# Start of a two-layer macaron kernel: first loads in another order with semaphores of their own, waits between the passes of the first product, first tile rounded ahead of the weights of k

## The chip, the cores and the metric

The kernel runs on all 8 cores of one Trainium2 chip. Every core runs the same program on its own two of the 16 sequences, without talking to the others. The metric is the device time in microseconds of the slowest core. In this text PE is TensorE (PEld its weight loads), DVE is VectorE, ACT is ScalarE, POOL is GpSimd, and SP is SyncE, which here issues all transfers.

## What is computed

The input x is 16 x 512 x 128. A feed-forward block (half weight), a gated recurrence, and the same feed-forward block again are added to it, each on its layer-normalised input. The block is two transformer layers:

```python
x = x + 0.5 * ffn(layernorm(x))
x = x + recurrence(layernorm(x))
x = x + 0.5 * ffn(layernorm(x))

def layer(x, wqkv, qs, ksc, wo, lg, lb, w1, b1, w2, b2):   # twice in ffn
    h = shift_token(x)                    # half of the features from the token before
    q, k, v = split(h @ wqkv, 3)          # 8 heads of 64
    q, k = l2norm(q) * qs, l2norm(k) * ksc
    q, k = rotary_xpos(q, k)
    x = x + local_attention(q, k, v) @ wo # windows of 64, each sees itself and the one before
    h = layernorm(shift_token(x)) * lg + lb
    a, g = split(h @ w1 + b1, 2)
    return x + (a * gelu(g)) @ w2 + b2
```

## The kernel before

**Tiling.** A tile is 128 tokens of both sequences of a core: four tiles, two calls of the block, two layers. A *pair* is one tile in one layer of one call (16 of them), a *unit* is one sequence of a pair (32). `hT` is the shifted, transposed input of a pair, from `Y`, which holds the transposed, normalised x.

**Two-part numbers.** The product with wqkv (`times_wqkv`, lines 496 to 501) is made of three passes into one PSUM bank. Input and weights are rounded to a narrower format (`hT`, `wqkv_hi`), and the remainders are kept (`hT_lo`, `wqkv_lo`). The passes are hi x hi (line 499), hT_lo x wqkv_hi (line 500) and hT x wqkv_lo (line 501). Each unit has three such products: q and k (`qk`), and v (`values`), 96 in all.

**Order.** Nothing is scheduled by a compiler. The tables `PE_AT`, `ACT_AT`, `POOL_AT` and `DVE_AT` give every stage a place number on its engine, and `in_order` sorts by it. Every engine works strictly through its list; semaphores tie the lists together. Loads are issued by SP in the order in which they are written (lines 445 to 462).

**The start.** The steps that the change and the prediction speak of are:

- `y_stats`, `y_aggr` (DVE), `y_std` (POOL), `y_norm` (DVE, gives `yn`), `y0_T` (PE, transposes `yn` with the identity in `cst`), `copy_y0` (ACT, fills `Y`): the first layer norm of a tile. DVE and POOL statistics need only the tile.
- `hi` (ACT, line 698) rounds `Y` to `hT`; `lo` (POOL, line 869) takes the remainder `hT_lo`.
- `round_wq`, `round_wk`, `round_wv` (ACT) round one third of wqkv each as it lands (`load_w[n]`); `rest_wq`, `rest_wk` (POOL) and `rest_wv` (DVE) take the remainders.
- `least_a` (DVE), `exp_of_a` (ACT), `softplus` (DVE): softplus of one parameter column in `small`, a chain of one-column operations in which each waits for the one before. Its result is needed only by the recurrence, much later.
- `half_bias` (ACT) scales two columns of `small`; `rope_0` (DVE) multiplies the rotary table of tile 0 by columns of `small`.
- `squares` (ACT) reads q and k from PSUM; `rope_of` (DVE, line 973) then makes the two rotary products of each; `rotate` (POOL, line 878) adds them.
- `bias_of_w1` (PE, line 641) is the first that waits for `load_2`, the last loads.

`small` has 275 columns: norm weights, biases and the parameter column in the first 19, then 256 columns of q and k scales. Its load and the load of the identity count on one semaphore, `load_c`, and whoever needs either waits for both (32). `qk` waits for `po_lo` (hT_lo is there) and for `set_lo` (the remainders of the weights) ahead of the first pass, so all three passes start together.

Of the kernel before, what the change touches and what calls it, by code (L numbers as in the profile page):

```python
# [23 lines left out]
LAYERS = 2  # L24
# [60 lines left out]
    PAIR: dict(hi="5 12 16 33 65 89 104 121 177 185 219 232 239 266 286 302",  # L85
# [28 lines left out]
    PAIR: dict(lo="3 9 12 28 52 71 81 93 125 130 153 161 167 187 202 215",  # L114
# [4 lines left out]
    ONCE: dict(rest_wq="1",  # L119
# [37 lines left out]
    ONCE: dict(least_a="3",  # L157
# [121 lines left out]
def build(nc, x_in, wqkv_in, wo_in, w1_in, w2_in, gate_in, small_in, consts, out):  # L279
    with ExitStack() as ctx:  # L280
# [152 lines left out]
        def _(sp):  # L433
# [253 lines left out]
        def _(act):  # L687
# [574 lines left out]
```

## Time and profile before

| what | us |
|---|---|
| median of 3 runs | 399.06 (398.65 to 399.24) |
| the profiled execution's own time | 399.27 |
| its span, first to last instruction on the slowest core (core 5) | 397.5 |
| spans of the other cores | 393.8 to 396.6 |
| busy PE / DVE / ACT / POOL on core 5 | 359.1 / 332.4 / 266.6 / 256.8 |

The rows of the trace are of the slowest core, and their times count from its first instruction. A row of the timeline gives start and duration; what stands in brackets is the time the engine was idle before, and what ended it. 1.8 us of the profiled execution's time lie outside the span.

### The profile page before, as it was taken

To read this page: it belongs to the slowest core of one execution; us is meant where nothing else is said; L and a number is where in the kernel's file an instruction comes from. 1 tells how busy PE (TensorE), PEld (TensorE's weight loads), DVE (VectorE), ACT (ScalarE), POOL (GpSimd) and SP (SyncE) were. 2 spreads that over 40 slices of the span, in tenths; PEclk is the share of its full clock that TensorE was granted. 3 is DMA by queue.
4 is the path that set the end of the run, shared out by engine and by line. 5 is a ranking of instruction groups with operands and counts; after the bars stand their busy time and mean duration, and the time that the engine had idled before them with its cause. 6 is when DMAs were issued, how large, how long until landed. Compare 5 with 4: busy or idle time off the path is not lost.

```text
span 397.5 us, 11009 instructions; the slowest of 8 cores (393.8 to 397.5 us)
## 1 busy us (share of the span) xinstructions
PE 359.1 (90%) x3672; PEld 293.0 (74%) x3672; DVE 332.4 (84%) x1197; ACT 266.6 (67%) x550; POOL 256.8 (65%) x383
## 2 busy tenths in 40 slices
PE   0777899999999999999888688899999999999996
PEld 0556777888788788887666476677888778878874
DVE  3998999989778798969799989999989999967532
ACT  3365465948876985689579865776866976674621
POOL 4579889869665675924356764788776877854210
PEclk9988899999999999999899969999999999999999
DMA  6941010010110210000021100200100220110000
GB/s 168 305 135 29 19 39 2 15 29 15 29 28 2 57 29 15 2 13 2 2 49 25 36 3 2 56 14 15 30 2 2 56 52 6 36 36 2 2 13 26
DMA packets 8871, 13.91 MB, mean 35 GB/s; under 512 B 1264, under 2 KB 3952, under 8 KB 8816
## 3 DMA queue, kind: packets, MB, share of 16 engines
q1 hardware_dynamic: 8816, 13.21, 13.2%
q8 instruction: 30, 0.49, 0.5%
q14 instruction: 25, 0.20, 0.2%
HBM read 5.23 MB, written 0.52 MB: 14 GB/s over the span
## 4 chain that ended last, share of the span: by engine, by line
PE 53%; DVE 23%; issue 11%; ACT 6%; POOL 4%; DMA 2%; DVEq 1%; SPq 1%; ACTq 0%; POOLq 0%
PE banks L523 13%; PE banks L609 7%; PE banks L589 6%; PE banks L573 6%; DVE rsin L973 4%; PE banks L550 4%; DVE rot L973 4%; PE banks L499 4%; DVE ss L980 3%; DVE S L994 3%; PE banks L500 3%; PE banks L501 3%; PE banks L634 3%; POOL S L900 2%; ACT sq L710 2%
## 5 line engine op out<-in xcount | busy, mean ns | idle before, releaser
L878 POOL TENSOR_TENSOR rot<-rot,rsin 128x512 f32<-128x512 f32 x64 | 81.0, 1281 | 19.6 <-DVE rsin L973 19.4
L900 POOL TENSOR_TENSOR S<-S,mn 128x512 f32<-128x512 f32 x64 | 68.0, 1071 | 14.8 <-DVE mn L994 13.9
L994 DVE CUSTOM_DVE_ANT_0 S<-banks,cst,rn 128x128 f32<-128x128 f32 x256 | 72.3, 347 | 5.1 <-issue 3.7
L499 PE MATMUL banks<-wqkv_hi,hT 128*128 128x512 f32 x96 | 44.8, 466 | 7.8 <-POOL hT_lo L871 4.0
L973 DVE TENSOR_TENSOR rot<-banks,rope 128x512 f32<-128x512 f32 x64 | 43.6, 681 | 8.8 <-ACT sq L710 8.6
L746 ACT ACTIVATE PT<-banks 128x512 f32<-128x512 f32 x64 | 37.0, 597 | 20.6 <-PE banks L523 17.1
L710 ACT ACTIVATE sq<-banks 128x512 f32<-128x512 f32 x64 | 35.7, 599 | 19.8 <-PE banks L501 11.7
L695 ACT ACT_TABLE_LOAD x35 | 44.9, 1283 | 4.6 <-POOL Va L866 3.1
L609 PE MATMUL banks<-mT,w 128*128 128x256 f32 (+1 forms) x192 | 45.0, 383 | 1.6 <-ACT mT L689 1.6
L523 PE MATMUL banks<-cst,S 128*128 128x128 f32 x256 | 39.5, 285 | 6.8 <-POOL S L900 4.2
L973 DVE TENSOR_TENSOR rsin<-banks,rope 128x512 f32<-128x512 f32 x64 | 43.5, 680 | 0.0
L609 PEld LDWEIGHTS banks<-mT,w 128*128 128x128 f32 (+1 forms) x192 | 32.8, 178 | 9.7 <-ACT mT L689 2.2
L501 PE MATMUL banks<-wqkv_lo,hT 128*128 128x512 f32 x96 | 39.7, 414 | 0.0
L500 PE MATMUL banks<-wqkv_hi,hT_lo 128*128 128x512 f32 x96 | 39.6, 413 | 0.0
L573 PEld LDWEIGHTS banks<-Va,PT 128*64 128x64 f32 x512 | 33.9, 142 | 7.0 <-issue 5.3
L523 PE MATMUL banks<-cst,rot 128*128 128x128 f32 x256 | 38.8, 276 | 0.3 <-DVE rsin L973 0.3
L573 PE MATMUL banks<-Vb,PT 128*64 128x65 f32 x512 | 38.8, 230 | 0.0
L573 PE MATMUL banks<-Va,PT 128*64 128x65 f32 x512 | 38.8, 230 | 0.0
L980 DVE TENSOR_REDUCE ss<-sq 128x16 f32<-128x1024 f32 x32 | 38.7, 1210 | 0.1
L523 PEld LDWEIGHTS banks<-cst,S 128*128 128x128 f32 x256 | 30.3, 146 | 11.4 <-POOL S L900 5.8
L550 PE MATMUL banks<-KT,QT 64*64 64x128 f32 x512 | 36.0, 280 | 0.0
L551 PE MATMUL banks<-KT,QT 64*64 64x128 f32 x512 | 36.0, 280 | 0.0
(134 smaller groups left out, 855.6 us busy)
## 6 DMA issues: line engine op xcount, KB each, us to landing
Va<-Vb SPq DMA_DIRECT2D x56, 130.0 KB, 2.3
w_in<-in_wqkv SPq DMA_DIRECT2D x3, 256.0 KB, 6.5
w_in<-in_wqkv SPq DMA_DIRECT2D x1, 768.0 KB, 11.8
w<-in_w SPq DMA_DIRECT2D x2, 341.0 KB, 8.0
xs<-in_x SPq DMA_DIRECT2D x4, 128.0 KB, 7.1
wo<-in_wo SPq DMA_DIRECT2D x1, 512.0 KB, 6.4
rope<-in_consts SPq DMA_DIRECT2D x1, 512.0 KB, 11.6
out<-xs SPq DMA_DIRECT2D x4, 128.0 KB, 1.8
```

Source lines behind the costliest of these rows:

```text
L499: pe.matmul(o, hi, wqkv_hi[:, u.layer, cols], start=True, stop=False)
L500: pe.matmul(o, lo, wqkv_hi[:, u.layer, cols], start=False, stop=False)
L501: return pe.matmul(o, hi, wqkv_lo[:, u.layer, cols], start=False, stop=True)
L523: m = pe.transpose(banks[bank][:, P * c:P * (c + 1)], chunk, ident)
L550: pe.matmul(o[0:64], q[:, 0:64], ka, start=True, stop=True)
L573: m = pe.matmul(banks[bank][keys, (DH + 1) * h:(DH + 1) * (h + 1)], PT[:, u.par, half, h, keys], v[:, u.seq, u.tile, 4 * half + h, :], sta ...
L609: m = pe.matmul(banks[bank][0:rows, WIDE * n:WIDE * (n + 1)], w1[:, p.layer, HID * n + first:HID * n + first + rows], mT[:, p.par, :], sta ...
L878: pool.tensor_tensor(c4[:, heads], c4[:, heads], s4[:, heads, 1::-1, :], ALU.add).then_inc(po_add, 1)
L900: pool.tensor_tensor(s4, s4, least, ALU.subtract).then_inc(po_S, 1)
L973: m = dve.tensor_tensor(buf[:, u.par, 512 * n:512 * (n + 1)].rearrange("p (h d) -> p h d", d=DH), q3, table, ALU.mult)
L980: dve.tensor_reduce(ss[:, u.par], sq[:].rearrange("p (h d) -> p h d", d=DH), AX.X, ALU.add)\
L994: m = dve.tensor_tensor_reduce(S[:, u.par, half, h % 4, :], banks[bank_of("scores", u.n, e)][:, P * j:P * (j + 1)], mask, rn[:, u.n % 4, h ...
```

## The change

The change concerns the order of work at the start and the waits of the product with wqkv.

1. **Loads.** `small` is loaded in two pieces: columns 0 to 18 third, with the semaphore `load_c` alone, and the 256 scale columns seventh, with `load_s`. The identity has a semaphore `load_i`. The order of the first loads becomes tile 0, weights of q, small's first piece, identity, weights of k, rotary table of tile 0, small's second piece, weights of v.
2. **Passes.** `times_wqkv` multiplies hi x hi, then hT x wqkv_lo, then hT_lo x wqkv_hi. The first pass waits for `hT` and the rounded weights, the second for the weights' remainder, the third for `hT_lo`. `rest_wk` has its own semaphore, `set_lo_k`.
3. **Places.** Some steps of the start change places on ACT, POOL and DVE.

```diff
@@ ACT_AT
-    PAIR: dict(hi="5 12 16 33 65 89 104 121 177 185 219 232 239 266 286 302",
+    PAIR: dict(hi="3 12 16 33 65 89 104 121 177 185 219 232 239 266 286 302",
...
@@ POOL_AT
-    PAIR: dict(lo="3 9 12 28 52 71 81 93 125 130 153 161 167 187 202 215",
+    PAIR: dict(lo="1 9 12 28 52 71 81 93 125 130 153 161 167 187 202 215",
...
@@ build
-        LOADS_C, LOADS_R, LOADS_2 = 16 * 2, 16 * 2, 16 * (3 + LAYERS)
+        LOADS_R, LOADS_2 = 16 * 2, 16 * (3 + LAYERS)
...
             load_tile(0)
-            sp.dma_start(cst[:, C_IDENT:C_MASK], consts[:, C_IDENT:C_MASK]).then_inc(load_c, 16)
             load_part(0)
-            sp.dma_start(small[:], small_in).then_inc(load_c, 16)
+            sp.dma_start(small[:, 0:S_QK], small_in[:, 0:S_QK]).then_inc(load_c, 16)
+            sp.dma_start(cst[:, C_IDENT:C_MASK], consts[:, C_IDENT:C_MASK]).then_inc(load_i, 16)
+            load_part(1)
             load_rope(0, 0, 1, load_r0)
-            load_part(1)
+            sp.dma_start(small[:, S_QK:S_ALL], small_in[:, S_QK:S_ALL]).then_inc(load_s, 16)
             load_part(2)
             load_tile(1)
...
-            sp.wait_ge(set_lo, 2)
+            sp.wait_ge(set_lo, 1)
+            sp.wait_ge(set_lo_k, 1)
             sp.wait_ge(set_lo_v, 1)
             sp.dma_start(w_in[:], wqkv_in[1]).then_inc(load_wn, 16)
...
+            def rest_of_w(u, n):
+                return (set_lo_next, 1) if u.layer else (set_lo, 1) if n == 0 else (set_lo_k, 1) if n == 1 else (set_lo_v, 1)
+
             def times_wqkv(o, u, n):
                 cols = slice(INNER * n, INNER * (n + 1))
                 hi, lo = hT[:, u.m % 2, u.seq], hT_lo[:, u.m % 2, u.seq]
                 pe.matmul(o, hi, wqkv_hi[:, u.layer, cols], start=True, stop=False)
-                pe.matmul(o, lo, wqkv_hi[:, u.layer, cols], start=False, stop=False)
-                return pe.matmul(o, hi, wqkv_lo[:, u.layer, cols], start=False, stop=True)
+                pe.wait_ge(*rest_of_w(u, n))
+                pe.matmul(o, hi, wqkv_lo[:, u.layer, cols], start=False, stop=False)
+                pe.wait_ge(po_lo, u.m + 1)
+                return pe.matmul(o, lo, wqkv_hi[:, u.layer, cols], start=False, stop=True)
 
             def qk(u):
-                pe.wait_ge(po_lo, u.m + 1)
+                pe.wait_ge(ac_hi, u.m + 1)
                 for n in range(2):
                     bank = bank_of("qk", u.n, n)
-                    pe.wait_ge(set_lo_next if u.layer else set_lo, 1 if u.layer else n + 1)
+                    pe.wait_ge(set_hi, 4 if u.layer else n + 1)
                     pe.wait_ge(*free(bank))
                     times_wqkv(banks[bank], u, n).then_inc(pe_qk, 1)
...
             def values(u):
                 bank = bank_of("values", u.n)
-                pe.wait_ge(po_lo, u.m + 1)
-                pe.wait_ge(set_lo_next if u.layer else set_lo_v, 1)
+                pe.wait_ge(ac_hi, u.m + 1)
+                pe.wait_ge(set_hi, 4 if u.layer else 3)
...
             def y0_T(p):
-                pe.wait_ge(load_c, LOADS_C)
+                pe.wait_ge(load_i, 16)
                 pe.wait_ge(dv_yn, p.begun + 1)
...
             def rope_0(p):
-                dve.wait_ge(load_c, LOADS_C)
+                dve.wait_ge(load_s, 16)
                 dve.wait_ge(load_r0, 16)
...
             def least_a(p):
-                dve.wait_ge(load_c, LOADS_C)
+                dve.wait_ge(load_c, 16)
```

`rope_rest` and `rope_1` (POOL) also wait for `load_s` in place of `load_c`; `half_bias` (ACT) and `bias_of_w1` (PE) for 16 on `load_c` in place of 32. On POOL, `lo` of the first pair now stands between `rest_wq` and `rest_wk`, where it stood behind both. Line numbers after the change are one to eight higher.

ScalarE, from the first rounding of weights on, before. `Y<-banks` is `copy_y0`, `hT<-Y` is `hi`, `gate_bh` is `half_bias`, `decay` is `exp_of_a`, the three `wqkv_hi<-w_in` are q, k and v:

```order
L689 ACTIVATE wqkv_hi<-w_in 128x512 [waits load_w0]
L835 ACTIVATE gate_bh<-small 128x2 [waits load_c]
L840 ACTIVATE decay<-decay 128x1 [waits set_d]
L689 ACTIVATE Y<-banks 64x2x128 [waits set_y,pe_y0]
L689 ACTIVATE Y<-banks 64x2x128
L689 ACTIVATE wqkv_hi<-w_in 128x512 [waits load_w1]
L689 ACTIVATE hT<-Y 128x256 [waits pe_v,ac_y0]
L689 ACTIVATE wqkv_hi<-w_in 128x512 [waits load_w2]
```

and after:

```order
L848 ACTIVATE decay<-decay 128x1 [waits set_d]
L697 ACTIVATE wqkv_hi<-w_in 128x512 [waits load_w0]
L697 ACTIVATE Y<-banks 64x2x128 [waits set_y,pe_y0]
L697 ACTIVATE Y<-banks 64x2x128
L697 ACTIVATE hT<-Y 128x256 [waits pe_v,ac_y0]
L697 ACTIVATE wqkv_hi<-w_in 128x512 [waits load_w1]
L697 ACTIVATE wqkv_hi<-w_in 128x512 [waits load_w2]
L843 ACTIVATE gate_bh<-small 128x2 [waits load_c]
```

`exp_of_a` moved ahead of the rounding of q's weights, `half_bias` behind that of v's, and `hi` ahead of that of k's weights.

VectorE, from the first aggregation of statistics on, before. `yn` is `y_norm`, the first two `decay` rows are `least_a`, `rope<-rope,small` is `rope_0`, and `softplus` begins with the row that waits for `set_z`:

```order
L1122 BN_AGGR ymv<-yst 128x2 x2
L1141 TENSOR_SCALAR yn<-xs,ymv,yrs 128x128 [waits pe_y0,po_yrs]
L1141 TENSOR_SCALAR yn<-xs,ymv,yrs 128x128
L1093 TENSOR_SCALAR decay<-small 128x1 [waits load_c]
L1094 TENSOR_TENSOR decay<-small,decay 128x1 [waits set_d]
L1074 TENSOR_TENSOR rope<-rope,small 128x256 [waits load_r0,load_c]
L1100 TENSOR_SCALAR decay<-decay 128x1 [waits set_z]
```

and after, where `rope_0` stands behind the last row of `softplus`:

```order
L1130 BN_AGGR ymv<-yst 128x2 x2
L1101 TENSOR_SCALAR decay<-small 128x1 [waits load_c]
L1102 TENSOR_TENSOR decay<-small,decay 128x1 [waits set_d]
L1149 TENSOR_SCALAR yn<-xs,ymv,yrs 128x128 [waits pe_y0,po_yrs]
L1149 TENSOR_SCALAR yn<-xs,ymv,yrs 128x128
L1108 TENSOR_SCALAR decay<-decay 128x1 [waits set_z]
```

`least_a` moved ahead of `y_norm`, and `rope_0` from ahead of `softplus` to behind it.

TensorE, the products of q and k of unit 0, before:

```order
L499 MATMUL banks<-wqkv_hi,hT 128x512 [waits ac_y0,set_lo,po_lo]
L500 MATMUL banks<-wqkv_hi,hT_lo 128x512
L501 MATMUL banks<-wqkv_lo,hT 128x512
L499 MATMUL banks<-wqkv_hi,hT 128x512 [waits set_p,set_lo]
L500 MATMUL banks<-wqkv_hi,hT_lo 128x512
L501 MATMUL banks<-wqkv_lo,hT 128x512
```

and after:

```order
L505 MATMUL banks<-wqkv_hi,hT 128x512 [waits ac_y0,set_hi,ac_hi]
L507 MATMUL banks<-wqkv_lo,hT 128x512 [waits set_lo]
L509 MATMUL banks<-wqkv_hi,hT_lo 128x512 [waits po_lo]
L505 MATMUL banks<-wqkv_hi,hT 128x512 [waits set_p,set_hi]
L507 MATMUL banks<-wqkv_lo,hT 128x512 [waits set_lo_k]
L509 MATMUL banks<-wqkv_hi,hT_lo 128x512 [waits po_lo]
```

Ahead of the first pass `ac_hi` and `set_hi` replace `po_lo` and `set_lo`, which moved to the third and the second pass; the remainder of the weights is now multiplied second.

## Rows read from the trace of the kernel before

**Rows 1.** The page, part 4: shares of the chain that ended last, by engine.

```profile
PE 53%; DVE 23%; issue 11%; ACT 6%; POOL 4%; DMA 2%; DVEq 1%; SPq 1%; ACTq 0%; POOLq 0%
```

**Rows 2.** Chain of waits, first 60 us: start us, duration us, what.

```profile
3.14 6.50 DMA w_in<-in_wqkv
...
10.36 1.27 POOL wqkv_lo L944
11.63 0.69 POOL hT_lo L871
...
13.15 0.43 PE banks L500
```

**Rows 3.** Timeline 0 to 26 us: start, us, engine, line, operation [idle before <-releaser].

```profile
3.19 0.29 DVE L1116 BATCH_NORM_STATS2 yst<-xs 128x6 f32<-128x128 f32 x1 [2.33 <-issue]
...
5.19 0.60 DVE L1141 TENSOR_SCALAR yn<-xs,ymv,yrs 128x128 f32<-128x128 f32 x2 [1.23 <-POOL yrs L915]
...
6.75 0.63 ACT L689 ACTIVATE wqkv_hi<-w_in 128x512 fp32r<-128x512 f32 x1 [2.17 <-DMA w_in<-in_wqkv]
...
8.00 0.69 PE L523 MATMUL banks<-cst,yn 128*128 128x128 f32 x2 [8.00 <-DMA small<-in_small]
...
8.77 0.20 ACT L840 ACTIVATE decay<-decay 128x1 f32<-128x1 f32 x1 [0.58 <-DVE decay L1094]
8.87 0.75 ACT L689 ACTIVATE Y<-banks 64x256 f32<-64x256 f32 x2
...
10.19 0.40 ACT L689 ACTIVATE hT<-Y 128x256 fp32r<-128x256 f32 x1
...
12.36 0.79 PE L499 MATMUL banks<-wqkv_hi,hT 128*128 128x512 f32 x1 [3.67 <-POOL hT_lo L871]
```

**Rows 4.** Timeline of SyncE: the issue of the load of the identity.

```profile
1.23 0.45 SPq L446 DMA_DIRECT2D cst<-in_consts  x1
```

**Rows 5.** DMA issues by line: KB each, median us from issue to landing.

```profile
cst<-in_consts SPq DMA_DIRECT2D x1, 64.0 KB, 3.5
```

**Rows 6.** Timeline of VectorE, 7 to 23 us.

```profile
7.98 0.15 DVE L1093 TENSOR_SCALAR decay<-small 128x1 f32<-128x1 f32 x1 [2.19 <-DMA small<-in_small]
...
8.65 0.41 DVE L1074 TENSOR_TENSOR rope<-rope,small 128x256 f32<-128x256 f32 x1
...
9.00 0.15 DVE L1100 TENSOR_SCALAR decay<-decay 128x1 f32<-128x1 f32 x1
...
13.04 0.49 DVE L1116 BATCH_NORM_STATS2 yst<-xs 128x6 f32<-128x128 f32 x2
...
14.83 0.69 DVE L973 TENSOR_TENSOR rot<-banks,rope 128x512 f32<-128x512 f32 x1 [0.55 <-ACT sq L710]
...
18.04 1.39 DVE L1141 TENSOR_SCALAR yn<-xs,ymv,yrs 128x128 f32<-128x128 f32 x2
...
22.20 0.69 DVE L973 TENSOR_TENSOR rot<-banks,rope 128x512 f32<-128x512 f32 x1 [0.61 <-ACT sq L710]
```

**Rows 7.** Timeline of TensorE: transposes of tile 1, and the first product with w1.

```profile
19.78 0.41 PE L523 MATMUL banks<-cst,yn 128*128 128x128 f32 x2 [0.34 <-ACT Vb L689]
...
30.78 2.55 PE L650 MATMUL banks<-small,w 128*128 128x1 f32 x24
```

**Rows 8.** Timeline of TensorE, 17.2 us: passes and weight load (PEld) in a row.

```profile
17.20 0.40 PE L501 MATMUL banks<-wqkv_lo,hT 128*128 128x512 f32 x1
17.21 0.19 PEld L499 LDWEIGHTS banks<-wqkv_hi,hT 128*128 128x128 f32 x1
17.44 0.40 PE L499 MATMUL banks<-wqkv_hi,hT 128*128 128x512 f32 x1
```

**Rows 9.** Waits of TensorE, 0 to 40 us: total, times, longest.

```profile
PE banks L499 <- POOL hT_lo L871: 4.0, 2, 3.7
```

**Rows 10.** Stretches: length, busy us (instructions) by engine, granted clock, DMA share, GB/s.

```profile
19.10:22.40 3.30, 1.16 (x8) 0.51 (x5) 2.65 (x13) 3.13 (x7) 2.51 (x5) 1.00 0.91 295
...
24.00:27.50 3.50, 3.50 (x10) 2.73 (x9) 3.47 (x6) 1.26 (x3) 3.42 (x5) 0.51 0.14 39
```

More of the change, by code:

```diff
@@ L93 @@
                   prefixes="159 174 191 212"),
-    NORMS: dict(copy_y0="3 11 15 32 176 183 218 231"),
-    ONCE: dict(round_wq="0",
+    NORMS: dict(copy_y0="2 11 15 32 176 183 218 231"),
+    ONCE: dict(round_wq="1",
                round_wk="4",
-               round_wv="6",
+               round_wv="5",
                round_next="26",
-               half_bias="1",
-               exp_of_a="2")}
+               half_bias="6",
+               exp_of_a="0")}
 POOL_AT = {
@@ L118 @@
     NORMS: dict(y_std="0 4 7 8 122 126 150 157"),
-    ONCE: dict(rest_wq="1",
+    ONCE: dict(rest_wq="0",
                rest_wk="2",
@@ L156 @@
                 y_norm="2 13 17 20 183 199 238 255"),
-    ONCE: dict(least_a="3",
+    ONCE: dict(least_a="1",
                rest_wv="7",
@@ L160 @@
                norm_of_w1="26",
-               softplus="5",
+               softplus="3",
                rest_next="39")}
@@ L367, in build @@
         banks = [twins[n // 2][:, n % 2] for n in range(8)]
-        load_c, load_m, load_r0, load_r, load_2, load_wn, stored = (
-            sem("load_c"), sem("load_m"), sem("load_r0"), sem("load_r"), sem("load_2"), sem("load_wn"), sem("stored"))
+        load_i, load_s, load_c, load_m, load_r0, load_r, load_2, load_wn, stored = (
+            sem("load_i"), sem("load_s"), sem("load_c"), sem("load_m"), sem("load_r0"), sem("load_r"), sem("load_2"), sem("load_wn"), sem("stored"))
         load_w = [sem(f"load_w{n}") for n in range(3)]
@@ L374, in build @@
         set_p, set_d, set_b1, set_z, set_y = sem("set_p"), sem("set_d"), sem("set_b1"), sem("set_z"), sem("set_y")
-        set_hi, set_lo, set_lo_v, set_lo_next = sem("set_hi"), sem("set_lo"), sem("set_lo_v"), sem("set_lo_next")
+        set_hi, set_lo, set_lo_k = sem("set_hi"), sem("set_lo"), sem("set_lo_k")
+        set_lo_v, set_lo_next = sem("set_lo_v"), sem("set_lo_next")
         set_rope, set_rope_2, set_rope_next, set_gb = (
@@ L643, in bias_of_w1 @@
                 pe.wait_ge(load_2, LOADS_2)
-                pe.wait_ge(load_c, LOADS_C)
+                pe.wait_ge(load_c, 16)
                 pe.wait_ge(*free(bank))
@@ L833, in half_bias @@
             def half_bias(p):
-                act.wait_ge(load_c, LOADS_C)
+                act.wait_ge(load_c, 16)
                 act.activation(gate_bh[:], small[:, S_GB:S_GB + 2], ACT.Copy, scale=0.5).then_inc(set_gb, 1)
@@ L929, in rope_1 @@
             def rope_1(p):
-                pool.wait_ge(load_c, LOADS_C)
+                pool.wait_ge(load_s, 16)
                 pool.wait_ge(load_r, LOADS_R)
@@ L935, in rope_rest @@
             def rope_rest(p):
-                pool.wait_ge(load_c, LOADS_C)
+                pool.wait_ge(load_s, 16)
                 pool.wait_ge(load_r, LOADS_R)
@@ L939, in rope_rest, with rest_part @@
                 pool.tensor_tensor(v, v, scale, ALU.mult).then_inc(set_rope_2, 1)
-            def rest_part(n):
+            def rest_part(n, done):
                 cols = slice(INNER * n, INNER * (n + 1))
@@ L944, in rest_part @@
                 pool.tensor_tensor(wqkv_lo[:, 0, cols], w_in[:, cols], wqkv_hi[:, 0, cols], ALU.subtract)\
-                    .then_inc(set_lo, 1)
+                    .then_inc(done, 1)
             stages = dict(lo=lo, refine=refine, rotate_q=lambda u: rotate(u, 0), rotate_k=lambda u: rotate(u, 1), norm_k=norm_k,
@@ L949, in _ @@
                           inverse_std=inverse_std, x_std=x_std, y_std=y_std, weigh=weigh,
-                          rest_wq=lambda p: rest_part(0), rest_wk=lambda p: rest_part(1))
+                          rest_wq=lambda p: rest_part(0, set_lo), rest_wk=lambda p: rest_part(1, set_lo_k))
             for stage, u in in_order(POOL_AT):
```

1 line of the change is left out of this document (removed).

## Prediction

> **What bounds the kernel now.** I read the page first: of the chain that ended last, TensorE carries 53% and VectorE 23% [rows 1]. The bulk of the kernel is a dense pipeline in a fixed order on every engine, and the change leaves nearly all of it alone. What it does touch is the first 23 us. There the chain of waits, read in order of time, shows a start-up in single file [rows 2]: the weights of k land (3.14 + 6.50 = 9.64), ScalarE rounds them, GpSimd takes their remainder until 11.63, then the remainder of the first tile (hT_lo), and only then, at 12.36, does TensorE begin its products; it had sat idle 3.67 us for that [rows 3].
>
> The timeline of the start shows why each step is where it is [rows 3]. The first tile lands early (its statistics run at 3.19) and yn is ready at 5.79 (5.19 + 0.60). It then lies there: the transposes of yn start at 8.00, released by the load of small. They need only the identity matrix, but both loads count on one semaphore. The identity had landed long before: issued at 1.23 [rows 4], 3.5 us to landing [rows 5], so about 4.73.
>
> Then I followed VectorE, since the rest of the start waits on it [rows 6]. From least_a at 7.98, when small lands, it works without a hole to 14.28 (14.83 less 0.55 idle); softplus alone, a string of dependent one-column operations, runs from 9.00 to 13.04. The first rotary product starts at 14.83, having waited 0.55 for ScalarE's squares. From there VectorE has no idle time of note until the rotary product of unit 1 at 22.20, which had waited 0.61 for squares, so VectorE was free at 21.59.
>
> So three strands run to 22.20: TensorE's (held by hT_lo), VectorE's (held by small) and ScalarE's between them. The gain is what the slowest of them gains.
>
> **Part 1: the order of the loads.** Before, in order: xs 128 KB, identity 64, weights of q 256, small 137.5. They were there at about 3.2, 4.73, 6.75 and 7.98 [rows 3 to 6]. After: xs 128, weights of q 256, 9.5 KB of small, identity 64. By bytes, the first piece of small is 393.5 KB deep, less than the weights of q were (448 KB, 6.75): from 4.73 to 6.75 the 256 KB took 2.02, so 64 KB less is 0.5 earlier, near 6.3. By places in the queue it is third, and the third landed at 6.75. The other end is 7.98, if the piece takes as long after the weights of q as the whole of small did (1.23). I take 6.75, the row it is nearest to in both counts: **1.23 us earlier** than 7.98. The identity, now fourth, is 457.5 KB deep, so near 6.8 by bytes and 7.98 by places. It is needed at about 8.05 (below), so it is hidden either way; past 8.05 it would cost what it is late.
>
> The Trainium skill, in "DMA: Bandwidth & Descriptors", section "Rules for kernel authors", speaks against this part: many small transfers should be joined into one, and one under 64 KB is mostly overhead. By that rule the 9.5 KB piece would land little sooner than the whole, and the sum would be near zero; the trace of before holds no transfer so small. What it would do here is rival 1.
>
> The second piece of small (128 KB) is covered: the loads up to the weights of k were 969.5 KB, there at 9.64 [rows 2]; the second piece is now as deep, and rope_0 wants it only at about 12.1. The weights of v move one place back, and their products start only after 15. One transfer more costs SP some 0.45 us of issue [rows 4] for all loads behind it; the first product that needs the last of them, at 30.78, had not waited for a load [rows 7].
>
> **Part 2: VectorE.** It now waits for the first piece of small ahead of y_norm, and queued behind that wait are y_norm, softplus and everything after. The string from that landing on, in durations of [rows 3, 6]: least_a 0.67 (7.98 to 8.65), y_norm 0.60, softplus 4.04 (9.00 to 13.04), rope_0 0.35 (8.65 to 9.00), then statistics of tile 1, the remainder of v's weights and the aggregation, 1.24 (13.04 to 14.28). The sum is 6.90, so the first rotary product can start at 6.75 + 6.90 = 13.65 against 14.83: **1.18 us earlier**. Moving y_norm behind the load costs 0.60, but the 0.55 idle before 14.83 goes too. The squares it waits for come at about 12.2 (below), so they no longer bind.
>
> **Part 3: ScalarE.** exp_of_a is first, so the rounding of q's weights stands behind least_a. That ends at 6.75 + 0.67 = 7.42; exp 0.20 and rounding 0.63 [rows 3] bring it to about 8.3, where before it began at 6.75. That delay is covered, since yn is ready only at 7.42 + 0.60 = 8.02; its two transposes take 0.69, to 8.75, the copy of Y 0.75, to 9.6 with the hand-overs, and the rounding of hT, now ahead of the weights of k, 0.40, to 10.0 against 10.59. The weights of k follow to 10.6, those of v to 11.2.
>
> **Part 4: GpSimd and TensorE.** hT_lo now stands ahead of the remainder of k's weights: 10.05 to 10.75 instead of 11.63 to 12.32; the remainder of k, 1.27, moves to 10.8 to 12.05 [rows 2]. TensorE's first pass needs hT alone and starts at about 10.05, **2.3 us earlier**. The second starts 0.6 to 0.8 later, and the third, 0.43 after that, finds hT_lo done. q is whole by 11.6, its squares at 12.2. The product of k waits before its second pass for the remainder until 12.1, and behind it waits the whole TensorE queue. From there 14 passes remain to the end of unit 1's values: 6.0 us at 0.43 a pass [rows 2], 3.4 at 0.24 [rows 8], and more likely the former for most of them, so between 16.5 and 18.1. The values are copied by 18.7 at the latest, and yn of tile 1 is ready at 18.04 + 1.39 - 1.18 = 18.25 [rows 6], so its transposes move from 19.78 [rows 7] to between 18.3 and 18.9, a gain of 0.9 to 1.5. The squares before 22.20 follow, and VectorE itself is free 1.18 before its old 21.59, at 20.4. So the rotary product of unit 1 gains 0.9 to 1.5; I take **1.3 us**: VectorE's own 1.18 and a little of the 0.61 it waited.
>
> **Part 5: the passes of every later product.** All 96 products change to hi-hi-lo with a wait ahead of each pass, 192 waits more. hT_lo was late for TensorE only twice, by 3.7 and 0.3 us [rows 9]; the second time VectorE's rotary product was next in line, so steady state gains nothing. What does a wait cost that is already met? Line 499 has two or three of them: met, it starts 0.24 after its forerunner, and its weight load 0.01 after the forerunner's start [rows 8]. So I take zero, with rival 2 as the other end.
>
> **Does the gain last?** After 22 us all orders are the old ones, and the loads that do not move with the start are done well ahead of use. So the shift is carried to the end, unless the clock eats it. Against the profiled execution: 399.27 less 1.3 is 397.97. That run stands 0.21 above the median of 399.06, so the median becomes **397.8**.
>
> **Rivals.**
> 1. The first piece of small lands as late as the whole did, at 7.98: a small load pays for its turn in the queue, not for its bytes. Then the first rotary product starts at 14.88 against 14.83 and yn is ready at 9.25; hT is rounded at 11.2, TensorE begins near 11.3, 1.1 early, and only part of the 0.61 before 22.20 is gained: 0 to 0.5, about 398.8. For it: small landed 1.23 after the weights of q. Against it: the third in the queue landed at 6.75, with more ahead of it. Chance 0.20, times from 398.2 to 399.1. (By the Trainium skill's rule above this is the likeliest.)
> 2. Slower: a wait between the passes, though met, keeps TensorE from loading the next weights under the running pass. With 53% of the chain on TensorE [rows 1], about 100 of the 192 waits lie on the path. Each costs up to one weight load, 0.19 [rows 8], 19 us in all; it decides from 1.3 / 100 = 13 ns a wait. At 30 ns it adds 3.0: 400.8. Against it stand rows 8. Chance 0.08.
> 3. The clock. TensorE starts earlier but with holes, and lies idle longer before 22. In the stretch 24.00 to 27.50 its granted clock was 0.51, the low level of 1.2 GHz, after TensorE had been busy 1.16 us of 3.30 in the stretch before 22.40, where it was still 1.00, 2.4 GHz [rows 10]. One low stretch more costs up to half of 3.5, 1.7 us: 397.8 + 1.7 = 399.5. Chance 0.10, two thirds of it within 0.2%.
> 4. More than the sum: small's piece lands at 6.3 and the clock rises sooner, so that the 1.7 to 2.3 us of TensorE's strand come through. About 396.5. Chance 0.10.
>
> **How the numbers follow.** My forecast, 397.2 to 398.3, has 0.52; the rivals have the other 0.48. A measurement of this kernel tells about 0.2%, 0.8 us, from no change, so faster means under 398.26. Faster: 0.50 + 0.10 + 0.03 of rival 1 = 0.63. Within: 0.02 + 0.17 + 0.07 = 0.26. Slower: 0.08 + 0.03 = 0.11. The range 396.3 to 399.2 leaves out rival 2, most of rival 3 and the low end of rival 4, near 0.2.
>
> **What would show it.** Right: small's first piece releases least_a near 6.75; the first pass starts near 10.0, released by hT; the second pass of k is idle until k's remainder, near 12.1; the first rotary product starts near 13.65 with no wait before it, that of unit 1 near 20.9; steps between met passes stay at 0.24. Wrong: least_a past 7.5; steps above 0.26 in stretches at the high clock; or a shift that is there at 22 us and gone by 60, with more of the low clock between.

## The result, and the profile after

| | before | changed |
|---|---|---|
| median, us (12 runs each) | 399.03 (398.34 to 400.03) | 397.62 (397.41 to 398.77) |
| ratio | | 0.9970, 95% interval 0.9962 to 0.9978 |
| span, mean of the eight cores, profiled run | 395.6 | 394.6 |

The change saves 1.4 us by the medians; the ratio says 0.30%, 1.2 us (interval 0.22 to 0.38%). It is faster, as forecast; 1.3 was expected. Runs in which one die shows a lower clock than the other are left out of all comparisons. The profiled execution took 397.6, of which 395.8 is the span of its slowest core, now core 2. The rows shown before the prediction were of core 5, then the slowest.

The page's chain by engine answers to [rows 1].

```profile
PE 52%; DVE 25%; issue 11%; ACT 6%; POOL 4%; DMA 1%; DVEq 1%; SPq 0%; ACTq 0%; POOLq 0%
```

VectorE's share of the chain is 2 points higher, TensorE's 1 lower. The chain of waits of the changed kernel, its first 21 us (start, duration, what), answers to [rows 2].

```profile
1.72 4.06 DMA small<-in_small
6.08 0.60 DVE yn L1149 x2
...
7.17 1.12 DVE decay L1111
...
13.03 0.57 DVE rot L981
...
19.03 0.61 DVE yn L1149 x2
19.74 0.66 PE banks L531 x2
20.40 0.43 PE banks L505
```

Before, the weights of k, GpSimd and TensorE made up this part of the chain. Now it is the first piece of small, and then VectorE alone until 19.6. The timeline of the start of the changed kernel (core 2; start, us, engine, line, operation, idle before and its releaser) answers to [rows 3] and [rows 6].

```profile
2.19 0.43 SPq L449 DMA_DIRECT2D cst<-in_consts  x1
...
5.81 0.15 DVE L1101 TENSOR_SCALAR decay<-small 128x1 f32<-128x1 f32 x1 [1.96 <-DMA small<-in_small]
6.00 0.16 DVE L1102 TENSOR_TENSOR decay<-small,decay 128x1 f32<-128x1 f32 x1
6.08 0.60 DVE L1149 TENSOR_SCALAR yn<-xs,ymv,yrs 128x128 f32<-128x128 f32 x2
...
6.75 0.29 PEld L531 LDWEIGHTS banks<-cst,yn 128*128 128x128 f32 x2 [6.75 <-DMA cst<-in_consts]
...
6.78 0.66 PE L531 MATMUL banks<-cst,yn 128*128 128x128 f32 x2 [6.78 <-DVE yn L1149]
...
6.99 1.28 POOL L952 TENSOR_TENSOR wqkv_lo<-w_in,wqkv_hi 128x512 fp32r<-128x512 f32 x1 [1.95 <-ACT wqkv_hi L697]
...
7.17 1.11 DVE L1111 TENSOR_TENSOR decay<-decay 128x1 f32<-128x1 f32 x1
...
8.28 0.42 ACT L697 ACTIVATE hT<-Y 128x256 fp32r<-128x256 f32 x1
...
8.75 0.79 PE L505 MATMUL banks<-wqkv_hi,hT 128*128 128x512 f32 x1 [1.31 <-ACT hT L697]
...
9.46 1.28 POOL L952 TENSOR_TENSOR wqkv_lo<-w_in,wqkv_hi 128x512 fp32r<-128x512 f32 x1
...
10.44 0.31 DVE L1115 TENSOR_TENSOR decay<-decay 128x1 f32<-128x1 f32 x1
...
10.79 0.29 PEld L507 LDWEIGHTS banks<-wqkv_lo,hT 128*128 128x128 f32 x1 [0.69 <-POOL wqkv_lo L952]
...
11.44 0.43 DVE L1082 TENSOR_TENSOR rope<-rope,small 128x256 f32<-128x256 f32 x1
...
12.95 0.65 DVE L981 TENSOR_TENSOR rot<-banks,rope 128x512 f32<-128x512 f32 x1
...
15.87 1.26 POOL L886 TENSOR_TENSOR rot<-rot,rsin 128x512 f32<-128x512 f32 x1 [0.30 <-DVE rsin L981]
...
16.12 1.35 DVE L1149 TENSOR_SCALAR yn<-xs,ymv,yrs 128x128 f32<-128x128 f32 x2
...
17.58 0.41 PE L531 MATMUL banks<-cst,yn 128*128 128x128 f32 x2 [1.29 <-issue]
...
20.00 0.69 DVE L981 TENSOR_TENSOR rot<-banks,rope 128x512 f32<-128x512 f32 x1 [0.36 <-ACT sq L718]
```

The identity's landing is told by its time from issue, 2.19 above and 4.2 in the row of the transfers:

```profile
cst<-in_consts SPq DMA_DIRECT2D x1, 64.0 KB, 4.2
```

Each of the four new waits shows. VectorE starts at 5.81 on the first piece of small; the identity, which landed at 6.36, is no longer in the way of `yn`, ready at 6.68 (the row at 6.75 names the identity as releaser, but it had landed before); the first pass starts on hT alone; and k's second pass waits 0.69 for k's remainder. VectorE then has no idle time before the first rotary product at 12.95, while TensorE is done with the products of unit 1 by 15.28 (the last pass starts at 14.88 and takes 0.40) and from there to 17.58 has only four transposes.

One core of one run is a poor ruler for 1 us, since cores differ by up to 3.7 us in span. All comparisons below therefore use the median over the eight cores of each profiled run:

| us | small's piece used | first pass | k's remainder pass | rotary product, unit 0 | unit 1 | unit 16 |
|---|---|---|---|---|---|---|
| before | 7.51 | 11.78 | 13.65 | 14.25 | 21.40 | 197.95 |
| changed | 5.80 | 8.75 | 10.79 | 12.94 | 20.07 | 196.97 |

("Used" is the start of least_a, "k's remainder pass" is k's second product pass, before with hT_lo, now with wqkv_lo, and the last three columns are the start of each unit's first rotary product.)

### The profile page after: what moved, and what is told of

Read it like the earlier page. It is cut to its first block, busy times and chain, and to the rows that moved or that the text cites. A ratio compares the mean times of both kernels' runs of the same rounds, so it can differ in the third digit from the quotient of the medians.

```text
span 395.8 us, 11010 instructions; the slowest of 8 cores (393.4 to 395.8 us)
## 1 busy us (share of the span) xinstructions
PE 359.6 (91%) x3672; PEld 292.6 (74%) x3672; DVE 332.5 (84%) x1197; ACT 266.7 (67%) x550; POOL 256.8 (65%) x383
## 4 chain that ended last, share of the span: by engine, by line
PE 52%; DVE 25%; issue 11%; ACT 6%; POOL 4%; DMA 1%; DVEq 1%; SPq 0%; ACTq 0%; POOLq 0%
PE banks L531 13%; PE banks L617 7%; PE banks L597 6%; PE banks L581 6%; DVE rsin L981 4%; PE banks L558 4%; DVE rot L981 4%; DVE ss L988 4%; DVE S L1002 3%; PE banks L505 3%; PE banks L642 3%; PE banks L509 2%; PE banks L507 2%; POOL S L908 2%; PE banks L633 2%
## 5 line engine op out<-in xcount | busy, mean ns | idle before, releaser
L886 POOL TENSOR_TENSOR rot<-rot,rsin 128x512 f32<-128x512 f32 x64 | 81.0, 1281 | 18.9 <-DVE rsin L981 18.8
L981 DVE TENSOR_TENSOR rot<-banks,rope 128x512 f32<-128x512 f32 x64 | 43.4, 678 | 8.0 <-ACT sq L718 7.8
L718 ACT ACTIVATE sq<-banks 128x512 f32<-128x512 f32 x64 | 35.7, 599 | 17.2 <-PE banks L509 9.6
L981 DVE TENSOR_TENSOR rsin<-banks,rope 128x512 f32<-128x512 f32 x64 | 43.4, 678 | 0.0
L531 PEld LDWEIGHTS banks<-cst,S 128*128 128x128 f32 x256 | 30.3, 146 | 11.4 <-POOL S L908 5.7
```

Of the source, the lines that this page charges most:

```text
L531: m = pe.transpose(banks[bank][:, P * c:P * (c + 1)], chunk, ident)
L886: pool.tensor_tensor(c4[:, heads], c4[:, heads], s4[:, heads, 1::-1, :], ALU.add).then_inc(po_add, 1)
L981: m = dve.tensor_tensor(buf[:, u.par, 512 * n:512 * (n + 1)].rearrange("p (h d) -> p h d", d=DH), q3, table, ALU.mult)
```

## The experiments

**Theory V** is the prediction's: VectorE's string, from the landing of small's first piece to the rotary products, sets the start, so the loads and the places of softplus and rope_0 make the gain. **Rival P**: the gain is TensorE's, which starts on hT alone. **Rival B**: bytes don't matter, only the place in the queue (rival 1). **Rival W**: the new waits cost something (rival 2).

### Which part of the change carries the gain

**e1** keeps the new passes and places, and takes back the loads: the old order, small whole, and one semaphore for small and the identity.

```diff
 load_tile(0)
+sp.dma_start(cst[:, C_IDENT:C_MASK], ...).then_inc(load_c, 16)
 load_part(0)
-sp.dma_start(small[:, 0:S_QK], ...).then_inc(load_c, 16)
-sp.dma_start(cst[:, C_IDENT:C_MASK], ...).then_inc(load_i, 16)
-load_part(1)
+sp.dma_start(small[:], small_in).then_inc(load_c, 16)
 load_rope(0, 0, 1, load_r0)
-sp.dma_start(small[:, S_QK:S_ALL], ...).then_inc(load_s, 16)
+load_part(1)
...
```

(Cut here, as in e2 and e7: the waits for these loads, which follow the semaphores.)

> The changed kernel with the loads and their semaphores as before: identity second, small whole and fourth, both on one semaphore. New passes and new places stay. Theory V (the gain is VectorE's string from small's landing to the first rotary product): small lands near 7.4 us again, the string of 7.1 puts the first rotary product near 14.5, no earlier than before (14.3 over the cores), so the time is 399.0 to 399.4 and the whole gain is gone. Rival P (the gain is TensorE's early first pass): the first pass still starts about 1 us before the old 11.9, so half of the gain or more stays, 398.2 or less.

**e2** is the kernel before with the new loads and semaphores alone: every table and pass is the old one.

```diff
-sp.dma_start(cst[:, C_IDENT:C_MASK], ...).then_inc(load_c, 16)
 load_part(0)
-sp.dma_start(small[:], small_in).then_inc(load_c, 16)
-load_rope(0, 0, 1, load_r0)
+sp.dma_start(small[:, 0:S_QK], ...).then_inc(load_c, 16)
+sp.dma_start(cst[:, C_IDENT:C_MASK], ...).then_inc(load_i, 16)
 load_part(1)
+load_rope(0, 0, 1, load_r0)
+sp.dma_start(small[:, S_QK:S_ALL], ...).then_inc(load_s, 16)
...
```

> The kernel before with the new loads and their semaphores alone; old places and old passes. Theory V: least_a starts near 5.8, but rope_0 still stands ahead of softplus and waits for the second piece of small (8.6 in the changed kernel), so softplus starts near 9.0 and the first rotary product comes at 14.2 to 14.4, as before: 398.8 to 399.2. If the loads alone were the gain, it would be 397.6, with the first rotary product near 13.0.

**e3** keeps loads and places, and puts the three passes back into the old order, with all waits ahead of the first.

```diff
-pe.matmul(o, hi, wqkv_hi[:, u.layer, cols], start=True, stop=False)
 pe.wait_ge(*rest_of_w(u, n))
-pe.matmul(o, hi, wqkv_lo[:, u.layer, cols], start=False, stop=False)
 pe.wait_ge(po_lo, u.m + 1)
-return pe.matmul(o, lo, wqkv_hi[:, u.layer, cols], start=False, stop=True)
+pe.matmul(o, hi, wqkv_hi[:, u.layer, cols], start=True, stop=False)
+pe.matmul(o, lo, wqkv_hi[:, u.layer, cols], start=False, stop=False)
+return pe.matmul(o, hi, wqkv_lo[:, u.layer, cols], start=False, stop=True)
```

> The changed kernel with the passes in the old order and every wait of a product ahead of its first pass; loads and places new. Theory V: the first rotary product stays near 13.0 with no wait for squares, and the time at 397.6, within 0.3. Rival P: TensorE's first pass waits for the remainder of the first tile (9.5 in place of 8.8) and the product of k for its remainder; it would lose 0.6 or more, 398.2 or above. A cost of met waits between passes would show here as a gain: 1 us or more below 397.6 for 10 ns a wait on half of the 192.

Measured, with ratios to the kernel before, and medians over the cores:

| | ratio | small used | first pass | rotary, unit 0 | unit 1 |
|---|---|---|---|---|---|
| e1 | 1.0000 (0.9989 to 1.0011) | 7.45 | 10.39 | 14.59 | 21.65 |
| e2 | 1.0037 (1.0023 to 1.0050) | 5.73 | 10.49 | 14.84 | 21.89 |
| e3 | 0.9983 (0.9959 to 1.0007) | 5.60 | 9.43 | 12.74 | 19.91 |

In e1 TensorE still begins 1.4 us earlier than before (10.39 against 11.78), and nothing is gained: the rotary products start where VectorE's string lets them. Rival P falls at the start. e3 shows the reverse: the first pass starts 0.7 later than in the changed kernel, and the rotary products do not. From the use of small to the first rotary product it is 7.14 us in the changed kernel, in e1 and in e3 alike (12.94 less 5.80, 14.59 less 7.45, 12.74 less 5.60), though small comes 1.85 apart.

e2 was to stay (theory V) or gain, and is slower by 0.37%. These are rows of its timelines of VectorE and GpSimd (core 0).

```profile
8.61 0.43 DVE L1075 TENSOR_TENSOR rope<-rope,small 128x256 f32<-128x256 f32 x1 [1.58 <-DMA small<-in_small]
8.95 0.15 DVE L1101 TENSOR_SCALAR decay<-decay 128x1 f32<-128x1 f32 x1
...
9.33 1.02 DVE L1103 TENSOR_TENSOR decay<-decay 128x1 f32<-128x1 f32 x1
10.39 0.64 DVE L1104 TENSOR_TENSOR decay<-decay 128x1 f32<-128x1 f32 x1
...
15.22 0.66 DVE L974 TENSOR_TENSOR rot<-banks,rope 128x512 f32<-128x512 f32 x1
```

```profile
9.07 1.26 POOL L945 TENSOR_TENSOR wqkv_lo<-w_in,wqkv_hi 128x512 fp32r<-128x512 f32 x1 [2.64 <-ACT wqkv_hi L690]
10.30 0.72 POOL L872 TENSOR_TENSOR hT_lo<-Y,hT 128x256 fp32r<-128x256 f32 x1
```

With the old places, rope_0 stands ahead of softplus and waits 1.58 for small's second piece, which now comes after the weights of k. The whole softplus is queued behind that wait and starts at 8.95, no earlier than before (9.00). That takes the gain away. Why e2 is even slower is shown in part. On this core and three others, L1103 and L1104 of softplus met GpSimd's operations; here they took 1.02 and 0.64 in place of 0.16, and softplus 5.11 us (8.95 to 14.06) against 4.04 before. On the other four cores softplus starts later still, at 9.6 to 9.9. Of e2's loss, 1.2 us by the medians and 1.5 by the ratio, only 0.5 is there at unit 1. The rest goes together with the clock: between 18 and 28 us the granted clock is 0.66 to 0.68 on six of its cores, where before it is 0.83 on seven and 1.00 on one. So the load order pays only with rope_0 behind softplus: the new places without the new loads (e1) gain nothing, and the loads with the old order on every engine lose.

e3's time was left open by its interval, so the same kernel was measured twice more. The first time (e11, with the expectation below in nearly the same words), on another chip, there is one run of the kernel before to set it against, and so no ratio.

> The kernel of e3 once more (passes in the old order with all waits ahead of the first, loads and places as in the changed kernel). Theory (the gain is VectorE's; TensorE's passes carry none): ratio as that of the changed kernel, 0.996 to 0.997. Rival P (passes that start ahead of their remainders are worth something on the way): nearer to the kernel before, 0.998 or more. Rival W (waits between passes cost something in steady state): below 0.995.

The ratio was 1.0008 (0.9962 to 1.0055), no sharper. The mean span over all cores was 393.8, 394.3 and 394.2 in e3, e11 and e12, against 395.6 to 395.7 for the kernel before beside them, and 394.4 for the changed kernel in its own 12 runs. By that mean e3 gains as much as the changed kernel. But its slowest core lies 2.4, 1.6 and 2.8 us above the mean, against 1.6 in the changed kernel's runs, and the metric is the slowest core. Whether the pass order does that in two series of three, or chance, is not settled: what the passes are worth in the metric stays open.

The steps between met passes decide rival W. From 45 us on, mean over all cores, the second pass starts 291 ns after the first and the third 232 after the second before the change, 290 and 232 after it, 289 and 232 in e3. A met wait costs nothing here: rival W falls.

### Do the bytes set the landing?

**e7** loads small whole, 137.5 KB, in the same third place in the queue; **e5** is the changed kernel itself, on the same chip.

```diff
-sp.dma_start(small[:, 0:S_QK], ...).then_inc(load_c, 16)
+sp.dma_start(small[:], small_in).then_inc(load_c, 16)
 sp.dma_start(cst[:, C_IDENT:C_MASK], ...).then_inc(load_i, 16)
 load_part(1)
 load_rope(0, 0, 1, load_r0)
-sp.dma_start(small[:, S_QK:S_ALL], ...).then_inc(load_s, 16)
...
```

> The changed kernel with small in one piece of 137.5 KB, third in the queue. If a load's turn in the queue sets its landing, small lands near 5.8 as its 9.5 KB piece did, and the time stays at 397.6. If its bytes do, 128 KB more arrive before it (0.6 to 0.8 at the 0.16 to 0.2 MB per us of the weights of q): small near 6.5, the first rotary product near 13.7, time 398.2 to 398.4.

> The changed kernel itself, beside the next three on the same chip, so that they can be set against it. Every theory: 397.3 to 398.0, first rotary product near 13.0 us, that of unit 1 near 20.0.

The ratios were 0.9981 (0.9970 to 0.9992) for e7 and 0.9961 (0.9945 to 0.9977) for e5. Mean landings over the cores: the weights of q at 5.57 and 5.62, small's load at 6.58 whole and 6.02 as a piece, so 1.0 and 0.4 after the load ahead of it. The 128 KB cost 0.56 at the landing and 0.49 at the first rotary product (13.75 against 13.26). Rival B falls: the place in the queue gives part of the gain, the size another.

### What limits the string next

**e4** takes least_a and softplus, which nothing early needs, out of the string: least_a goes behind y_norm, and softplus, in four pieces, to between 102 and 120 us. **e6** is e4 with the statistics of tiles 1 and 2 placed behind the first rotary products as well.

```diff
-exp_of_a="0"
+exp_of_a="6"
...
-least_a="1", softplus="3"
+least_a="3", softplus_0="92", softplus_1="100", softplus_2="101", softplus_3="102"
...
-y_stats="0 6 10 12 ...", y_aggr="1 8 14 15 ..."
+y_stats="0 9 11 12 ...", y_aggr="1 9 14 15 ..."
```

(The last pair is e6 alone.)

> The changed kernel with softplus cut into four pieces on VectorE, put where it is idle for others (three gaps of 0.9 to 1.2 us between 105 and 119 us); least_a stands behind y_norm, exp_of_a behind the rounding of the weights. Theory V: with the string of 4.9 us out of the start, the first rotary product is bound by the remainder of v's weights or by the squares, near 11.0 in place of 12.95, that of unit 1 near 18.1 in place of 20.0; the gain of 1.9 lasts as far as the pieces fit the gaps: 395.7 to 396.3. Rival P: the start is bound by TensorE's strand, so the time stays within 0.5 of 397.6.

> Softplus late and in pieces as before, and the statistics of tiles 1 to 3 on VectorE behind the rotary products of unit 0 in place of between them. With softplus late the first rotary product came only at 11.8, because the statistics of tile 1 waited for its load until 10.7. Theory V, with loads as VectorE's next bound: the first rotary product now waits for the squares alone, 11.0 to 11.3, that of unit 1 comes near 19.0 (19.6 there, 20.0 in the changed kernel): 396.4 to 397.0. If the softplus kernel was bound by TensorE's strand, nothing moves against it: 397.2 to 397.6.

**e8** leaves softplus where the change put it and gives three of its operations one tensor input instead of two.

```diff
-link(dve.tensor_tensor(sc, z, w, ALU.mult))
-link(dve.tensor_tensor(s2, sc, sc, ALU.mult))
+link(dve.tensor_scalar(sc, z, w, None, ALU.mult))
+link(dve.tensor_scalar(s2, sc, sc, None, ALU.mult))
...
-link(dve.tensor_tensor(q, q, sc, ALU.mult))
+link(dve.tensor_scalar(q, q, sc, None, ALU.mult))
```

> The changed kernel with the three two-input operations of softplus written as one-input operations with a column as the scalar; the same arithmetic. In the changed kernel one of them took 1.11 us in place of 0.16 and ended when GpSimd's remainder of q's weights did. If that is a clash between two-input operations of VectorE and GpSimd's, the string shortens by 0.95, the first rotary product comes near 12.0, that of unit 1 near 19.1, time 396.6 to 396.9. If the operation was long for another reason (a late semaphore, a write not yet done), nothing moves: 397.6.

| | ratio | rotary, unit 0 | unit 1 |
|---|---|---|---|
| e5, the changed kernel | 0.9961 (0.9945 to 0.9977) | 13.26 | 20.43 |
| e4 | 0.9960 (0.9944 to 0.9977) | 11.87 | 19.58 |
| e6 | 0.9960 (0.9945 to 0.9975) | 11.42 | 19.73 |
| e8 | 0.9949 (0.9936 to 0.9963) | 12.61 | 20.08 |

All three fell short of their expectations, and none can be told apart from e5 by its ratio. The first rotary product comes 1.4 (e4) and 1.8 (e6) earlier than in e5, of which 0.85 and 0.70 are left at unit 1. Part of e4's lead may not be the edit: it ran on another chip than the other three, and its tile 1 landed at 10.63 on average, e5's at 11.02. In e8 small is used 0.31 earlier than in e5 (5.72 against 6.03), so its string is shorter by 0.34 of the 0.95 expected. In e4 VectorE, free of softplus, reaches tile 1's statistics before the tile (core 1).

```profile
8.58 0.82 DVE L1082 TENSOR_TENSOR rope<-rope,small 128x256 f32<-128x256 f32 x1 [2.48 <-DMA small<-in_small]
10.82 0.29 DVE L1133 BATCH_NORM_STATS2 yst<-xs 128x6 f32<-128x128 f32 x1 [1.42 <-issue]
...
13.64 0.29 DVE L1133 BATCH_NORM_STATS2 yst<-xs 128x6 f32<-128x128 f32 x1 [0.41 <-issue]
```

The profile puts these waits down to issue, but what these operations wait for are the loads of tiles 1 and 2, which landed at 10.79 and 13.61 on this core. In e8 the second of these waits was 0.87 (core 2, where tile 2 landed at 14.56), and L1117 met GpSimd:

```profile
9.36 1.28 POOL L952 TENSOR_TENSOR wqkv_lo<-w_in,wqkv_hi 128x512 fp32r<-128x512 f32 x1
...
9.94 0.72 DVE L1117 SCALAR_TENSOR_TENSOR decay<-decay 128x1 f32<-128x1 f32 x1
...
14.60 0.29 DVE L1124 BATCH_NORM_STATS2 yst<-xs 128x6 f32<-128x128 f32 x1 [0.87 <-issue]
```

So both halves were tried together and apart. **e9** is e8 with the last two-input operation replaced too, and tile 2 loaded right behind tile 1. **e10** is the changed kernel with that load alone.

```diff
-link(dve.scalar_tensor_tensor(out=w, in0=q, scalar=2.0, in1=w, op0=ALU.mult, op1=ALU.add))
+link(dve.tensor_scalar(w, q, 2.0, w, ALU.mult, ALU.add))
...
 load_tile(1)
+load_tile(2)
 sp.dma_start(cst[:, C_MASK:C_ROPE], ...).then_inc(load_m, 16)
 load_rope(0, 1, TPS, load_r)
-load_tile(2)
 load_tile(3)
```

(The first pair is e9 alone.)

> All the two-input operations of softplus become operations with one tensor input (the last one of e8 too), and the load of tile 2 is issued right behind that of tile 1, ahead of the masks (128 KB) and of the other positions' rotary table (384 KB). Theory (VectorE's string sets the start, its operations are stretched by GpSimd where they take two inputs, and in e8 the string's gain was lost again to the load of tile 2, which landed at 14.2 and held the statistics of tile 2): softplus takes 4.0 or less instead of 4.55, the first rotary product starts near 12.0 (e8: 12.6, changed kernel 12.9), tile 2 lands one load behind tile 1, about 11.6, its statistics wait for nothing, and the rotary product of unit 1 starts near 19.2 (20.1). If this lasts to the end, 0.8 us below the changed kernel, ratio to the kernel before 0.993 to 0.995. Rival (past the first 15 us something else sets the pace: GpSimd's rotates, or the clock): the first rotary product comes early and that of unit 1 stays at 19.8 to 20.1; ratio 0.995 to 0.996.

> The changed kernel with the load of tile 2 issued right behind that of tile 1, and nothing else. Theory (VectorE's string sets the start; in the changed kernel it reaches the statistics of tile 2 at about the time at which the tile lands): tile 2 lands near 11.6 instead of 13.8, which is 0.4 to 0.6 ahead of where VectorE needs it; first rotary product unchanged at 12.9, that of unit 1 0.3 to 0.6 earlier, 19.5 to 19.8; ratio 0.995 to 0.996. Rival (TensorE or GpSimd hold unit 1): nothing moves, 20.1, ratio 0.996.

| | ratio | tile 2 landed | rotary, unit 0 | unit 1 | unit 16 |
|---|---|---|---|---|---|
| e9 | 0.9930 (0.9916 to 0.9944) | 11.4 | 11.99 | 19.11 | 194.34 |
| e10 | 0.9967 (0.9955 to 0.9978) | 11.8 | 12.92 | 19.98 | 196.72 |

Theory V gave e9 12.0 and 19.2. VectorE's timeline of e9 (core 6) has softplus in 3.95 (6.65 to 10.60), and no idle time at the statistics:

```profile
7.28 0.21 DVE L1111 TENSOR_SCALAR decay<-decay 128x1 f32<-128x1 f32 x1
...
10.09 0.21 DVE L1117 TENSOR_SCALAR decay<-decay 128x1 f32<-128x1 f32 x1
...
10.60 0.48 DVE L1082 TENSOR_TENSOR rope<-rope,small 128x256 f32<-128x256 f32 x1
...
12.17 0.65 DVE L981 TENSOR_TENSOR rot<-banks,rope 128x512 f32<-128x512 f32 x1
...
13.35 0.28 DVE L1124 BATCH_NORM_STATS2 yst<-xs 128x6 f32<-128x128 f32 x1
...
19.23 0.69 DVE L981 TENSOR_TENSOR rot<-banks,rope 128x512 f32<-128x512 f32 x1 [0.36 <-ACT sq L718]
```

e10 alone gains nothing clear, as its rival said, but for another reason: in the changed kernel tile 2 had landed before VectorE came to its statistics on seven of eight cores (core 2: 13.64, statistics at 14.13). Only when the string is shorter does the load bind, as in e8, and only then can moving it pay. e9 beats both kernels: 396.05 us against 398.80 of the kernel before beside it, intervals clear of the changed kernel's 0.9970.

Of e9's lead over the changed kernel, 0.96 us is there at unit 1 and 2.6 at unit 16. The second part goes together with TensorE's clock; that it comes from it is argued, not shown. These are the rows of the granted clock (PEclk, the column after the five engines' busy times) in stretches over the start: first the changed kernel on core 2, then e9 on its cores 0 and 6.

```profile
core 2: us, PE busy (x) PEld busy (x) DVE busy (x) ACT busy (x) POOL busy (x), PEclk, DMA share, GB/s
0.00:19.74 19.74, 8.04 (x27) 4.88 (x27) 13.92 (x59) 9.27 (x19) 12.03 (x29) 0.98 0.83 230
19.74:25.00 5.26, 5.26 (x14) 3.94 (x15) 4.97 (x8) 2.91 (x10) 4.31 (x8) 0.50 0.71 209
```

```profile
core 0: us, PE busy (x) PEld busy (x) DVE busy (x) ACT busy (x) POOL busy (x), PEclk, DMA share, GB/s
...
19.23:25.00 5.77, 5.03 (x25) 3.80 (x24) 5.74 (x8) 3.42 (x11) 4.61 (x7) 1.00 0.84 260
...
core 6: us, PE busy (x) PEld busy (x) DVE busy (x) ACT busy (x) POOL busy (x), PEclk, DMA share, GB/s
...
19.23:25.00 5.77, 5.31 (x17) 3.81 (x16) 5.73 (x8) 3.42 (x10) 4.82 (x8) 0.70 0.72 219
```

The low level, 1.2 GHz, holds the changed kernel's core 2 from 19.74 to 25.00; e9's core 0 is at 2.4 GHz there. Five of e9's eight cores show 1.00 in that stretch; core 6, its slowest, shows 0.70. Mean granted clock over the whole span: 0.980 to 0.984 on those five cores, 0.968 on core 6. But core 1, with 0.72 in that stretch, has 0.982 over the whole and the shortest span of all, 391.2, so this one stretch doesn't decide. Why e9's clock differs was not tested.

## Why the prediction held, point by point

**The total, 1.3 us: right** (1.4 by the medians, 1.2 by the means). The mechanism too: VectorE's string behind small's landing. But two of its terms were off in opposite directions, the landing's gain by 0.48 and the string's growth by 0.35 (0.40 where I had 0.05), and that they nearly cancel is luck.

**Part 1, small's landing: too small.** I took 6.75 against 7.98, a gain of 1.23. The first piece landed at 5.81 on core 2, and over the cores the gain was 1.71 (7.51 to 5.80). Counting bytes was nearer than counting places; even the bytes' 6.3 was late, since the weights of q, now second, landed at 5.45 on average and the piece 0.35 behind them. That joined loads of at least 64 KB are better, the rule of the Trainium skill that I weighed ("DMA: Bandwidth & Descriptors", "Rules for kernel authors"), does not hold here for a load that someone waits for: e7 joins the pieces and loses 0.49 at the first rotary product. The identity landed at 6.36 on core 2 and at 6.24 on average, ahead of both counts (near 6.8 and 7.98), so it stayed hidden behind yn (6.68), on seven cores with 0.2 to 0.7 to spare, on core 4 with nothing.

**Part 2, VectorE's string: too short.** I summed 6.90. On core 2 it took 7.14 (5.81 to 12.95): least_a 0.27 instead of 0.67, y_norm 0.52, softplus 4.84 (6.60 to 11.44) instead of 4.04, rope_0 0.35, the rest 1.16. Two of softplus's operations met GpSimd's remainder of weights (below): L1111 took 1.11 instead of 0.16, L1115 0.31. The rows that I priced them from held such meetings too, one in least_a and one in softplus (below), 0.40 and 0.27 of the 0.67 and 4.04; I took both as the operations' own price. By medians the string grew by 0.40, from 6.74 (14.25 less 7.51) to 7.14, and 1.71 less 0.40 is the 1.31 by which the first rotary product moved. I said 1.18.

**Part 3, ScalarE: right, earlier.** hT was done at 8.70 instead of 10.0; the landing gives 0.94 of it and the shorter least_a 0.40. The rounding of q's weights never bound.

**Part 4, TensorE: right, and without weight, as forecast.** The first pass started 3.0 earlier (11.78 to 8.75; I said 2.3), k waited for its remainder until 10.79, and unit 1's values ended at 15.28 on core 2, below my 16.5 to 18.1, since k's second pass began 1.3 earlier than I had it and the steps were down to 0.23 by 12.1 (passes start at 12.11, 12.34 and 12.56). TensorE then waited for VectorE, so none of this reached the rotary product of unit 1. That moved by 1.33 (21.40 to 20.07), where I took 1.3, and e1 and e3 show that up to there it is VectorE's alone.

**Part 5 and rival 2: a met wait costs nothing**, as said: 290 and 232 ns a step against 291 and 232.

**Rival 1 fell** with the landing itself, 5.80 and not 7.98; e7 adds that the size counts. **Rival 3**, the clock, showed on one core, the slowest: core 2 is at 0.50 all through 19.74 to 25.00, 5.26 us, where [rows 10] has one low stretch of 3.50. Between 18 and 28 us its granted clock is 0.66, but 0.83 on six other cores and 1.00 on one, as before the change on seven and one. What that cost there is not shown; it was no bar. **Rival 4** had its landing (5.8, below its 6.3) but not its time: TensorE's strand was never the last.

**Does it last?** 1.33 at unit 1, 0.98 at unit 16, 1.0 in the mean span of the profiled runs, 1.4 in the medians of all runs. Between single profiled runs such a difference is less than what the clock makes on one core; a loss on the way is not shown.

## What to carry to other kernels

Split a load when one consumer waits for a few of its columns, and then follow the other piece: its first reader must not stand ahead of the work that the first piece set free (in e2 that took the gain away). Cost a string of tiny operations not only by its rows but by what runs beside it in its new place; a two-input operation of VectorE beside GpSimd took seven times its row here (1.11 against 0.16). When a string is shortened, look for the load that binds next: moved by itself it was worth nothing clear (e10), together with the shorter string 0.4% (e9 against the changed kernel), part of which goes with the clock.

## What the runs showed of the hardware that was not expected

VectorE's one-column operations with two tensor inputs in SBUF, started while GpSimd ran a tensor_tensor of 256 or 512 columns, lasted until GpSimd's operation ended. In the changed kernel L1111 starts at 7.17 and ends at 8.28, GpSimd's L952 at 8.27 (6.99 + 1.28); L1115 ends at 10.75, the next L952 at 10.74. In e8, the same products with the second input as a scalar column took 0.21 beside the same GpSimd operation, while the one that still had two tensor inputs (L1117, 9.94 + 0.72 = 10.66) again ended with GpSimd's (9.36 + 1.28 = 10.64). The kernel before had two such meetings, which I had read as the price of least_a and of softplus:

```profile
7.46 1.26 POOL L944 TENSOR_TENSOR wqkv_lo<-w_in,wqkv_hi 128x512 fp32r<-128x512 f32 x1 [2.31 <-ACT wqkv_hi L689]
...
8.17 0.56 DVE L1094 TENSOR_TENSOR decay<-small,decay 128x1 f32<-128x1 f32 x1
...
11.59 0.72 POOL L871 TENSOR_TENSOR hT_lo<-Y,hT 128x256 fp32r<-128x256 f32 x1
...
11.89 0.43 DVE L1107 TENSOR_TENSOR decay<-decay 128x1 f32<-128x1 f32 x1
```

They end at 8.73 and 12.32, GpSimd's at 8.72 and 12.31. The Trainium skill has this in "SBUF — State Buffer", "Who interferes with whom": a VectorE instruction with two inputs in SBUF contends with a GpSimd instruction that reads SBUF, and one with a single input, outside certain fast modes, does not. On the one-column operations these traces agree with both halves, with 1.11 and 0.21 for the same product.

A single tensor input is no safeguard for wider operations. The two operations that make `yn` of tile 1, 128 columns each, take 1.35 us at 16.12 beside GpSimd's L886 (15.87 to 17.13), and 0.60 at 6.08 and at 19.03. [rows 6] has the same in the kernel before, 1.39 at 18.04. Whether the Trainium skill's exception of certain fast modes covers this, no run here tells. These 0.75 us stand in VectorE's string ahead of unit 1, and no experiment was made on them. Two tensor inputs of which one is in PSUM were not held: `rot` (L981) took 0.63 to 0.69 in all its 64 operations, 0.67 at 14.53 beside GpSimd's L886 (14.28 to 15.57).
